# Score matmuls of 128 feature rows become pairs of 64-row matmuls on the two halves of the array

### What is the reference?

```python
# 1: x = norm(x + down(topk_mask(silu(x Wg^T)) * (x Wu^T)))
# 2: cross attention, H = 16 heads, dk = 8, M = 4 maps per head
def proj(x, W, bias):                      # feature = h*32 + d*4 + m
    y = (x @ W.T + bias).reshape(b, s, H, dk, M)
    return jnp.transpose(y, (0, 2, 1, 3, 4))
qh, kh, vh = (interfere(z) for z in (qh, kh, vh))      # mixes the 4 maps of a head
scores  = jnp.einsum('bhqdm,bhkdm->bhqkm', qh, kh) / math.sqrt(dk)
weights = jax.nn.softmax(scores, axis=3)               # over k
out     = jnp.einsum('bhqkm,bhkdm->bhqdm', weights, vh) # then @ Wo.T + bo
# 3: x = norm(x + x Wb^T + bb + routed low-rank experts(x))
```

### Which lines change?

The features of q and k are ordered by pair of maps within each chunk of 128: the first 64 rows hold maps 0 and 1 of the four heads, the last 64 rows hold maps 2 and 3. The order comes from the right operand with which the weights are turned, so it needs no separate pass. A turn's two score matmuls now each contract over 64 rows, one on rows 0 to 63 and one on rows 64 to 127, and write the first 256 columns of bank 0 and of bank 1. Every turn uses both banks, so scores(n) waits for the subtraction of n-1. The queries exist in two copies in place of four. The keys are written by GpSimd (POOL) with four scaled copies over all 128 rows (the scale is one on a head's rows and zero elsewhere) in place of a fill with zeros once and four copies of 32 rows.

```diff
-        qx = wd_flat[:, 2048:4096].rearrange("p (c b m q) -> p c b m q", c=KC, b=BT, m=M)
+        qx = wd_flat[:, 2048:3072].rearrange("p (c b m q) -> p c b m q", c=KC, b=BT, m=2)
...
-        score_ps = [ps[:, 0, :], ps[:, 1, :]]
+        score_ps = ps[:, 0:2, 0:256]
+        scores_by_head = score_ps.rearrange("p a (h k) -> p a h k", k=S)
...
+        def by_pair(v):
+            return v.rearrange("p (j a m) -> p a j m", a=2, m=2)
...
-                    rhs = blk[:, oc, :] if kind == "qkv" else ident[:, :]
+                    rhs = {"qk": by_pair(blk[:, oc, :]), "v": blk[:, oc, :]}.get(kind, ident[:, :])
...
-            step_(nc.gpsimd.memset(kx, 0.0))
...
                 for h in range(HC):
-                    q0 = 32 * h
-                    nc.gpsimd.tensor_copy(kx[q0:q0 + 32, :, b, h, :],
-                                          kb[q0:q0 + 32, :, (u % 2) * P + b * S:(u % 2) * P + b * S + S]
-                                          ).then_inc(sm["kx_done"], 1)
+                    nc.gpsimd.tensor_scalar(kx[:, :, b, h, :],
+                                            kb[:, :, (u % 2) * P + b * S:(u % 2) * P + b * S + S],
+                                            hcol[:, h:h + 1], None, ALU.mult).then_inc(sm["kx_done"], 1)
...
-                    pe.wait_ge(sm["qx_done"], M * (n // 4 + 1))
-                if n >= 2:
-                    pe.wait_ge(sm["sub_done"], n - 1)
+                    pe.wait_ge(sm["qx_done"], 2 * (n // 4 + 1))
+                if n >= 1:
+                    pe.wait_ge(sm["sub_done"], n)
                 for mp in range(2):
-                    ins = mm(score_ps[g % 2][:, mp * 256:(mp + 1) * 256],
-                             qx[:, c, b, 2 * mp:2 * mp + 2, :], kx[:, c, b, :, :], start=True, stop=True)
+                    rows = slice(S * mp, S * mp + S)
+                    ins = mm(score_ps[:, mp, :], qx[rows, c, b, :, :], kx[rows, c, b, :, :], start=True, stop=True)
                 ins.then_inc(sm["score_mm"], 1)
...
-                for m in range(M):
+                for m in range(2):
                     nc.scalar.activation(qx[:, :, b, m, :], qb[:, :, (u % 2) * P + b * S:(u % 2) * P + b * S + S],
                                          ACT.Copy, scale=mcol[:, m:m + 1]).then_inc(sm["qx_done"], 1)
```

More of the change, by code:

```diff
@@ L74, in decoder_kernel @@
         alpha = sb("alpha", [P, 1])
-        mcol = sb("mcol", [P, M])
+        mcol = sb("mcol", [P, 2])
+        hcol = sb("hcol", [P, HC])
+        hsum = sb("hsum", [P, 2 * HC])
         half = sb("half", [P, 1])
@@ L281, in decoder_kernel @@
             down_panel(p0)
-        square_panel(wk, wk2, "qkv")
-        square_panel(wv, wv2, "qkv")
-        square_panel(wq, wq2, "qkv")
+        square_panel(wk, wk2, "qk")
+        square_panel(wv, wv2, "v")
+        square_panel(wq, wq2, "qk")
         square_panel(wo, wo2, "wo")
@@ L493, in keys_out @@
                 for h in range(HC):
-                    q0 = 32 * h
-                    nc.gpsimd.tensor_copy(kx[q0:q0 + 32, :, b, h, :],
-                                          kb[q0:q0 + 32, :, (u % 2) * P + b * S:(u % 2) * P + b * S + S]
-                                          ).then_inc(sm["kx_done"], 1)
+                    nc.gpsimd.tensor_scalar(kx[:, :, b, h, :],
+                                            kb[:, :, (u % 2) * P + b * S:(u % 2) * P + b * S + S],
+                                            hcol[:, h:h + 1], None, ALU.mult).then_inc(sm["kx_done"], 1)
                     pool.wait_ge(sm["kx_done"], HC * hf + h + 1)
+            pool.wait_ge(sm["blk_done"], 1)
             pool.wait_ge(sm["unit_mm"], NUNITS)
@@ L540, in folded_biases @@
                 for c in range(KC):
-                    mm(ps[:, 6, 2 * c:2 * c + 2], blk[:, c, :], bcol[:, 0:2, c], start=True, stop=True)
+                    mm(ps[:, 6, 2 * c:2 * c + 2], blk_tmp[:, c, :], bcol[:, 0:2, c], start=True, stop=True)
                 for c in range(KC):
@@ L1109, in interference @@
                 dve.wait_ge(sm["small_loaded"], 16 * 7)
-                step_(V.tensor_reduce(mcol[:], ident[:].rearrange("p (a m) -> p m a", m=M), AX.X, ALU.add))
+                step_(V.tensor_reduce(hsum[:], ident[:].rearrange("p (z r) -> p z r", r=P // (2 * HC)), AX.X, ALU.add))
+                V.tensor_tensor(hcol[:], hsum[:, 0:HC], hsum[:, HC:2 * HC], ALU.add)
+                step_(V.tensor_reduce(mcol[:], ident[:].rearrange("p (a m) -> p m a", m=2), AX.X, ALU.add))
                 step_(V.tensor_scalar(mcol[:], mcol[:], float(DK) ** -0.5, None, ALU.mult))
@@ L1118, in interference @@
                     step_(V.tensor_tensor(blk[:, c, :], blk_tmp[:, c, :], ident[:], ALU.add))
+                    V.tensor_copy(blk_tmp[:, c, :].rearrange("p (a j m) -> p a j m", a=2, m=2), by_pair(blk[:, c, :]))
                     ins = V.tensor_scalar(bcol_bc[:, c, :], ones, bcol[:, 2, c:c + 1], None, ALU.mult)
@@ L1258, in row_max @@
                     dve.wait_ge(sm["sub_done"], n - 1)
-                sc = score_ps[g % 2].rearrange("p (r k) -> p r k", k=S)
-                V.tensor_reduce(smax[:, g % 2, :], sc, AX.X, ALU.max).then_inc(sm["max_done"], 1)
+                V.tensor_reduce(smax[:, g % 2, :].rearrange("p (a h) -> p a h", a=2), scores_by_head, AX.X,
+                                ALU.max).then_inc(sm["max_done"], 1)
             def less_max(u, g):
@@ L1266, in less_max @@
                     dve.wait_ge(sm["exp_done"], n - 1)
-                sc = score_ps[g % 2].rearrange("p (r k) -> p r k", k=S)
-                mb = smax[:, g % 2, :].rearrange("p (r a) -> p r a", a=1).to_broadcast([P, 8, S])
-                V.tensor_tensor(sub[g % 2].rearrange("p (r k) -> p r k", k=S), sc, mb,
+                mb = smax[:, g % 2, :].rearrange("p (m h a) -> p m h a", m=2, a=1).to_broadcast([P, 2, HC, S])
+                V.tensor_tensor(sub[g % 2].rearrange("p (m h k) -> p m h k", m=2, k=S), scores_by_head, mb,
                                 ALU.subtract).then_inc(sm["sub_done"], 1)
@@ L1299, in biased @@
                 if p >= 1:
-                    dve.wait_ge(sm[free], 16 * p)
+                    dve.wait_ge(sm[free], (16 if free == "kx_done" else 8) * p)
                 bb = bias[:, 2 * half_:2 * half_ + 2].rearrange("p (c a) -> p c a", a=1).to_broadcast([P, 2, 2 * P])
```

### What did one profiled run look like?

One profiled execution on the slowest core, in us unless ns is written; L12 is line 12 of the kernel. 1 busy time (PEld: TensorE's weight loads), 2 busy tenths in 40 slices (PEclk: granted clock), 3 DMA queues, 4 the chain that ended last, 5 costly groups with the idle time before them and its releaser, 6 DMA issues.

```text
span 604.7 us, 8699 instructions
## 1 busy us (share of the span) xinstructions
PE 552.2 (91%) x3096; PEld 444.0 (73%) x3096; DVE 384.5 (64%) x910; ACT 243.5 (40%) x445; POOL 106.0 (18%) x274
## 2 busy tenths in 40 slices
PE   4887999999999999798999999999999999999954
PEld 3776766758586766577778897887978879787733
DVE  3457274745647284945467677966779667887843
ACT  4383616244351715333344444333443334444401
POOL 6010201112020201004211030210402104040210
PEclk9889999999999999899999999999999999999987
DMA  8925000000000000233000000000000000000000
GB/s 264 353 71 188 2 0 2 0 0 2 0 1 0 2 0 1 105 140 72 28 8 2 1 2 35 18 1 19 1 1 19 1 18 1 18 3 18 0 18 18
DMA packets 15149, 21.64 MB, mean 36 GB/s; under 512 B 4920, under 2 KB 5432, under 8 KB 15104
## 3 DMA queue, kind: packets, MB, share of 16 engines
q1 hardware_dynamic: 14784, 20.53, 10.2%
q0 software_dynamic: 320, 0.53, 0.4%
HBM read 18.96 MB, written 2.10 MB: 35 GB/s over the span
## 4 chain that ended last, share of the span: by engine, by line
PE 72%; DVE 17%; ACT 4%; issue 4%; DMA 3%; POOL 1%; SPq 0%; DVEq 0%; POOLq 0%; ACTq 0%
PE ps L548 13%; PE ps L550 12%; PE ps L549 12%; PE ps L629 11%; PE ps L766 6%; PE ps L742 5%; PE ps L752 3%; PE ps L561 3%; DVE smax L1260 2%; DMA work<-in_L_attn_w_gate 2%; DVE stage L1269 2%; PE ps L622 2%; PE ps L714 1%; PE ps L731 1%; DVE stats L1214 1%
## 5 line engine op out<-in xcount | busy, mean ns | idle before, releaser
L548 PE MATMUL ps<-wsplit,xsplit 128*128 128x512 f32 (+1 forms) x288 | 117.8, 409 | 6.0 <-DVE xsplit L1477 4.3
L550 PE MATMUL ps<-wsplit,xsplit 128*128 128x512 f32 (+1 forms) x288 | 110.7, 384 | 0.0
L549 PE MATMUL ps<-wsplit,xsplit 128*128 128x512 f32 (+1 forms) x288 | 110.4, 383 | 0.0
L998 ACT ACTIVATE stage<-stage 128x512 f32<-128x512 f32 x64 | 40.4, 631 | 121.2 <-DVE stage L1269 121.0
L629 PE MATMUL ps<-wdT,work 128*128 128x512 f32 (+1 forms) x176 | 80.3, 603 | 0.0
L548 PEld LDWEIGHTS ps<-wsplit,xsplit 128*128 128x128 f32 x288 | 55.7, 193 | 18.6 <-DVE xsplit L1477 6.0
L742 PE MATMUL ps<-wdT 128*128 128x256 f32 x256 | 66.7, 383 | 0.4 <-POOL wdT L495 0.4
L549 PEld LDWEIGHTS ps<-wsplit,xsplit 128*128 128x128 f32 x288 | 55.6, 193 | 10.5 <-issue 1.4
L550 PEld LDWEIGHTS ps<-wsplit,xsplit 128*128 128x128 f32 x288 | 55.1, 191 | 10.0
L929 ACT ACTIVATE work<-ps 128x512 f32<-128x512 f32 (+1 forms) x96 | 50.3, 540 | 24.2 <-PE ps L622 14.5
L629 PEld LDWEIGHTS ps<-wdT,work 128*128 128x128 f32 (+1 forms) x176 | 32.3, 192 | 35.1 <-issue 33.5
(11 more groups left out here) (162 smaller groups left out, 930.8 us busy)
## 6 DMA issues: line engine op xcount, KB each, us to landing
stage<-in_L_attn_w_gate SPq DMA_DIRECT2D x2, 1024.0 KB, 5.8
work<-in_L_attn_w_up SPq DMA_DIRECT2D x2, 1024.0 KB, 15.3
stage<-in_L_attn_w_down SPq DMA_DIRECT2D x2, 1024.0 KB, 5.1
work<-in_ctx SPq DMA_DIRECT2D x8, 256.0 KB, 2.9
out<-work SPq DMA_DIRECT2D x8, 256.0 KB, 2.0
xs<-in_x SPq DMA_DIRECT2D x1, 1792.0 KB, 15.5
stage<-in_L_xattn_Wk SPq DMA_DIRECT2D x1, 1024.0 KB, 5.6
stage<-in_L_xattn_Wv SPq DMA_DIRECT2D x1, 1024.0 KB
```

Source lines behind the costliest of these rows:

```text
L548: mm(dst, a[1], b[0], start=first, stop=False)
L549: mm(dst, a[0], b[1], start=False, stop=False)
L550: return mm(dst, a[0], b[0], start=False, stop=last)
L998: nc.scalar.activation(pr[g % 2], sub[g % 2], ACT.Exp).then_inc(sm["exp_done"], 1)
```

### What were the times without the change?

| what | value |
|---|---|
| time, median of 3 runs | 604.11 us (603.46 to 606.82) |
| profiled execution | 606.42 us, its span 604.7 us |
| mean granted TensorE clock | 0.981 |
| PE busy | 552.2 us, 91% of the span |
| DVE busy | 384.5 us, 64% |
| ACT busy | 243.5 us, 40% |
| POOL busy | 106.0 us, 18% |

### What happened to the run time?

The kernel now needs 0.51% more time.

| | before | after |
|---|---|---|
| time, median of 20 runs each | 606.79 us (603.46 to 608.34) | 609.89 us (605.83 to 615.66) |
| profiled execution, span | 604.7 us | 609.5 us |
| mean granted TensorE clock | 0.981 | 0.970 |
| PE busy | 552.2 us | 548.8 us |
| POOL busy | 106.0 us | 138.6 us |

The changed kernel is slower by about half a per cent: the ratio is 1.0051, with a 95% interval of 1.0026 to 1.0075. The forecast was 593 us, faster by over 2%. It started from 604.11 us, the median of 3 runs; over 20 runs the kernel before stands at 606.79 us.

A forecast was written before the change was run, and what follows sets the result against it. The prediction took TensorE to bound the attention stage. From 604 us it took 25 us for the overlapping score matmuls and added 14 us for the new wait, giving 593 us, with a range of 577 to 613 us.

The forecast's parts named there:

- both of its terms: Attention stage: about 25 us off TensorE's queue from overlapping score matmuls, and 14 us added by scores waiting for the subtraction.
- TensorE bounds the stage: Attention stage, 400 to 460 us: TensorE busy 57.9 of 60 us, so time taken from its queue comes off the end.
- the gain: A turn's two score matmuls on different array halves and banks overlap in part: 0.4 us per turn, about 25 us.
- full overlap: Score matmuls: if the two overlap wholly, a turn costs about half, 0.52 us, and 33 us go.
- discount for the order of issue: Score matmuls: records are issued in order, so only part of the overlap is expected, 0.4 us per turn.
- The new wait: Scores(n) wait for the previous turn's subtraction: about one turn in three, 0.25 to 1.05 us; 13 us in all, taken as 14.
- the surcharge for a faster TensorE: Wait before the scores: a faster TensorE reaches it sooner, making it somewhat more than 13 us; 14 us taken.
- the wider key writes lie off the path: GpSimd's wider key copies, like ScalarE's two spared copies, lie off the path; no time in the sum.
- The other way that the forecast named: Score matmuls: halves don't overlap, each costs as now, the wait remains; about 618 us. Slower by over 0.5% had chance 0.26.

### Why was the prediction wrong?

The main cause of the outcome: putting 64-row matmuls between 128-row ones costs TensorE two thirds of what running the two halves side by side saves. From the last matmul ahead of the scores to the first one behind them, a turn took 0.98 us before, 0.84 us with the pair, and 1.27 us with both 64-row matmuls on one half, so that they can't overlap. The form thus costs 0.29 us per turn, 18.6 us in all, and the overlap gives back 27 us: 9 us are left of the 25 us forecast. In the profiled execution a lower clock of TensorE and more idle time took these 9 us and a little more. The times of the kernels agree. With full 128-row matmuls and the same new wait the kernel took 609.95 us (kernel before in that series: 607.6 us), with the 64-row matmuls on one half 626.8 us, and with the pair overlapping 609.9 us (kernel before: 606.8 us).

The measured 609.9 us lies within the range that was stated, 577 to 613 us. That is luck and no support for the forecast: both of its terms were too large, their errors cancelled in part (9 less 2 us in place of 25 less 14), and a loss that it didn't name carried the time across the range to its slow side.

- That TensorE bounds the stage, so that time taken from its queue comes off the end, was right as far as the runs show. With two halves that could not overlap, each turn took 0.43 us longer, 27 us in all, and the kernel became 17 us slower, while the waits shrank.
- The step that failed was the gain, taken as 0.4 us per turn or 25 us, from full overlap (0.52 us) less a discount for the order of issue. The two matmuls overlap nearly wholly, starting 6 to 7 ns apart, but from the last matmul ahead of the scores to the first one behind them a turn gained 0.14 us (978 to 843 ns), or 9 us in all. The forecast priced the matmuls and not the borders around them. A full-height weight load of 190 ns is laid under the running matmul, so that 256-column passes start 216 ns apart. On the way into and out of the 64-row form the next start comes 0.09 us later each way, and the first pass in the form takes 0.10 us longer: the second starts 320 ns after it. The Trainium skill says that changing the tiling mode drains TensorE (TensorEngine Tiling (Array Packing), Tiling Modes, Key Properties); the trace agrees with that: a tiny 64-row matmul per turn put into the kernel before delayed the next ones by 0.26 us more than a 128-row one, and made the kernel 10.6 us slower than it. The Trainium skill says that a weight load is pulled ahead of running matmuls when it goes to rows of the array that don't conflict with theirs, or to a background weight buffer (TensorE: Matmul & The Clock Gate, Part 3, The mechanism). Rows alone don't explain the late second pass: with both matmuls on the same 64 rows only the second pass was late, and the third and fourth started 216 ns after the one before. Why the first pass in the form takes longer stays open.
- The new wait, taken as 14 us, costs 2 to 3 us. Alone in the old kernel it made 607.6 us into 609.95 us, ratio 1.0042. The forecast added up how late each subtraction would be, 13 us. But the matmuls that turn the probabilities stand next in the queue and wait for an exponential that follows the same subtraction, and 3.4 us of their waits had gone once the scores waited. The forecast named this, but set it only against the surcharge for a faster TensorE, so that 13 us became 14. The terms as measured, 9 us of gain and 2 to 3 of loss, give about 600 us from 606.8.
- The rest up to 609.9 us, about 10 us, was not in the forecast. In the profiled execution TensorE's clock was at 1.2 GHz for 13.7 us of the attention stage, where it kept 2.4 GHz throughout before; TensorE was busy for all of that time, so about half of it, an estimated 6.8 us, is lost. Idle time in the stage is the other part, 21.1 us against 18.3 us with the wait alone. The executions bear the clock out: the seven of the twenty with a mean clock of 0.978 or more took 606.5 us in the median, the eight with 0.970 or less 613.1 us. But even those seven only equal the kernel before (606.8 us), 6 us above the 600 us that the terms give. They have no profile, so it isn't known how much of these 6 us is idle time and how much a short stretch at the lower clock.
- What lowers the clock was not isolated. The fall at 321 us came behind 22 us in which TensorE had been busy for 17.5 us, where it was 19.4 before; the kernel with the wait alone was busy for only 17.9 us there and kept its clock. All four kernels with the scores in the 64-row form (the changed one, the one with the banks released earlier, the one with plain copies of the keys, the one with both matmuls on one half) show such stretches in this stage, 10 to 14 us each, and the four without them show none, the one with a tiny 64-row matmul in each turn included. Idle time doesn't tell the two groups apart: with both matmuls on one half TensorE was idle for 11.8 of 270 us, less than the 13.7 us before, and its clock still fell. Each kernel has one profile.
- That the wider key writes lie off the path was nearly right. They took 0.93 us each in place of 0.39, and with a plain copy of 0.40 us the kernel took 609.2 us in place of 609.9. That is within the uncertainty of both; 1 or 2 us are possible.
- The other way that the forecast named, no overlap and the wait on top, 618 us, did not occur, and its price was too low as well. Two 64-row matmuls that don't overlap are not as dear as two full ones, they are dearer: 626.8 us.
- Releasing the banks 0.7 us earlier in each turn removed most of the wait for them, from 9.1 to 1.7 us, but the kernel didn't become faster (614.8 us). The wait moved to the exponential. Most of the slowdown against the changed kernel goes with a lower clock ahead of the attention stage: at equal mean clocks it is about 1 us.

### What carries over to other kernels?

Price a matmul on part of the array by the time from the last matmul ahead of it to the first one behind it, not by its own busy time: here 20.7 us of busy time were 9 us of queue. A single pair of short matmuls between full-height ones pays 0.29 us for the change of form at each pair. Several pairs in a row should share that price, since only the ways in and out and the first pass cost more; no run here tested it. When a buffer is given up, look at what stands next in the queue: a wait that ends shortly before another wait on the same chain costs only the difference.

### What did the runs show of the hardware that was not expected?

- A 64-row matmul between 128-row ones costs 0.26 us more than a 128-row one of the same size (513 against 252 ns from the last matmul ahead to the first behind), although it has half the rows.
- Two 64-row fp32 matmuls on the two halves of the array started 6 to 7 ns apart in both of their passes, into different banks.
- Of four 64-row passes in a row on the same half, only the second came late, 320 ns after the first; the others followed at 216 ns.
- A GpSimd multiplication of 128 x 256 by a column took 0.93 us; a copy took 0.40 us on 128 partitions and 0.39 on 32.
- The changed kernel's times spread over 9.8 us (605.83 to 615.66) where those before spread over 4.9 us. The time goes with the mean granted clock: 0.978 to 0.981 for the executions of 605.8 to 607.9 us, 0.962 to 0.970 for those of 611.2 to 615.7 us. Only one of them has a profile, so where the clock fell in the others isn't known.
